# Attention scores in rings of three banks, a head at a time, with value products of two slots together, loads issued from ScalarE and a regrouped setup

### Which function is being tuned?

```python
mod = (silu(c) @ wmod).reshape(2, 6, 1, 512)
sa, ca, ga, sb, cb, gb = (mod[:, i] for i in range(6))
ga = sign(ga) * max(abs(ga), 0.25); gb = sign(gb) * max(abs(gb), 0.25)
h = layernorm(x) * (1 + ca) + sa
q, k, v = h @ wq.T, h @ wk.T, h @ wv.T          # 16 heads of 32; rotary on q and k
probs = softmax(where(causal, q @ k.T / sqrt(32), -inf))
x = x + ga * ((probs @ v) @ wo.T)
h = layernorm(x) * (1 + cb) + sb
x = x + gb * ((silu(h @ w_gate.T) * (h @ w_up.T)) @ w_down.T)
```

### What does the change do?

- In attention the 24 products for the maxima go through a ring of three banks, where it was two. The transposed scores are handed over by head, 512 columns at a time, through three banks; before, two heads at once through two wide tiles of two banks. ScalarE takes each slot's exponential in two halves.
- TensorE issues the value products of two slots together in every second slot; nothing in the slots between. The output of a pair is taken one slot later.
- The loads of q and k of pairs 1 to 15, and of the residual input, are issued from ScalarE's stream; before, from SyncE's.
- In the setup tiles 2 and 3 have buffers and banks of their own; VectorE modulates tiles 1 and 3, ScalarE 0 and 2; the two rotary tables are turned one after the other through one tile, with other work between; the order of the splits is changed.
- The wait for the last low parts before the feed-forward loop becomes one wait by chunk inside it.

```diff
-EVAC_AT = (5, 10)
+EVAC_AT = (6, 11)
 RECIP_AFTER, HIGH_AFTER = 2, 7
+RING, NW = 3, 3
...
+
+
+def batch(slot):
+    if slot == NSLOT:
+        return [slot - 1]
+    return [slot - 2, slot - 1] if slot % 2 and slot > 1 else [0] if slot == 1 else []
...
+        xn_first = [sb(f"xn_first{k}", D, F32, (20 + 2 * k) * KB) for k in range(2)]
+        h1_first = [sb(f"h1_first{k}", D, F32, (24 + 2 * k) * KB) for k in range(2)]
...
+        max_bank = [bank[2][:, :], bank[3][:, :], wide[0][:, 0:TC]]
+        exp_bank = [wide[1][:, 0:TC], wide[1][:, TC:2 * TC], wide[0][:, TC:2 * TC]]
...
-            return bank[2 + (NRING * pair + k) % 2]
+            return max_bank[(NRING * pair + k) % RING]
+
+        def ring_before(pair, k):
+
+            return NRING * pair + k - (2 if pair == 0 else RING) + 1
+
+        def xn_of(i):
+            return xn_first[i - 2] if i in (2, 3) else xn1[i % 2]
+
+        def h1_of(i):
+            return h1_first[i - 2] if i in (2, 3) else h1[i % 2]
+
+        def t_bank(i):
+            return bank[i] if i < 4 else bank[i % 2]
+
+        def by_act(i):
+
+            return 0 if i in (1, 3) else {0: 1, 2: 2}.get(i, i - 1)
...
+        def load_qk(eng, pair):
+
+            b, r = divmod(pair, GP)
+            gg, h = divmod(2 * r, H // 2)
+            for rows, parts in enumerate((slice(0, 4, 2), slice(0, 4, 3), slice(1, 3))):
+                src = qk_scr[b, gg, :, parts, h:h + 2, :].rearrange("d w u t -> d w (u t)")
+                dst = qk[pair % NV][rows * DH:(rows + 1) * DH, :].bitcast(F32).rearrange("p (w n) -> p w n", w=2)
+                eng.dma_start(dst, src).then_inc(qk_in[pair % NV], 16)
...
-                after(pe, h_done, i - 1)
+                if i == 5:
+                    pe.wait_ge(hv_done, 1)
+                elif i >= 4:
+                    pe.wait_ge(h_done, 1 if i == 4 else by_act(i - 2))
                 for f in range(NF):
-                    inst = nc.tensor.transpose(bank[i % 2][:, f * P:(f + 1) * P], xn1[i % 2][:, f * P:(f + 1) * P], ident[:, :])
+                    inst = nc.tensor.transpose(t_bank(i)[:, f * P:(f + 1) * P], xn_of(i)[:, f * P:(f + 1) * P], ident[:, :])
...
 
                 c, t = divmod(i, TPC)
+                if i < 2:
+                    pe.wait_ge((h_done, hv_done)[i], 2)
...
-                item = NRING * pair + k
-                after(pe, ring_read, item - 1)
+                after(pe, ring_read, ring_before(pair, k))
...
-                item = NRING * pair + NRING - 1
-                after(pe, ring_read, item - 1)
+                after(pe, ring_read, ring_before(pair, NRING - 1))
                 pe.wait_ge(m_step, 3 * (pair + 1))
                 c0 = (pair % 2) * 4 * NI
                 nc.tensor.matmul(ring_bank(pair, NRING - 1)[0:4 * NI, 0:P], m_cols[:, c0:c0 + 4 * NI], ident_r[:, :],
                                  start=True, stop=True).then_inc(m_turned, 1)
 
-            def score_t(slot):
+            def score_t(slot, u):
 
                 pair, j = divmod(slot, NS)
-                after(pe, exp_done, slot - 1)
-                if j == 0:
+                n = 2 * slot + u
+                after(pe, exp_done, n - NW + 1)
...
-                for u in range(2):
-                    c = u * TC
-                    for kt, q0, width in EXP_PIECES[j]:
...
+                c = 0
+                for kt, q0, width in EXP_PIECES[j]:
+                    k0 = (2 + u) * S + kt * P
+                    inst = nc.tensor.matmul(exp_bank[n % NW][:, c:c + width], tile[0:3 * DH + 2, k0:k0 + P],
+                                            tile[0:3 * DH + 2, u * S + q0:u * S + q0 + width], start=True, stop=True)
+                    c += width
...
                 pair, j = divmod(slot, NS)
-                pe.wait_ge(exp_done, slot + 1)
+                pe.wait_ge(exp_done, 2 * slot + 2)
...
-            for i in range(2):
-                transpose_xn(i)
-            pe.wait_ge(table_x, 2)
-            for tile, ps in ((cos_x, wide[0]), (sin_x, wide[1])):
+            def turn_table(tile, ps):
                 for t in range(NI):
                     for r in range(4):
                         inst = nc.tensor.matmul(ps[32 * r:32 * (r + 1), t * P:(t + 1) * P], tile[:, t * DH:(t + 1) * DH], ident[:, :],
                                                 start=True, stop=True)
                 inst.then_inc(table_t, 1)
-            pe.wait_ge(table_out, 2)
+
+            for i in range(2):
+                transpose_xn(i)
+            pe.wait_ge(table_x, 2)
+            turn_table(cos_x, wide[0])
+            for i in range(2, 4):
+                transpose_xn(i)
             mod_row_sums(1)
+            pe.wait_ge(table_out, 1)
+            turn_table(sin_x, wide[0])
             pe.wait_ge(sel_done, 1)
             mod_columns(1)
-            for i in range(2, 5):
-                transpose_xn(i)
+            transpose_xn(4)
+            pe.wait_ge(table_out, 2)
             pe.wait_ge(wqkv_hi_done, 2)
...
             pe.wait_ge(ring_read, NRING)
-            score_t(0)
+            score_t(0, 0)
+            score_t(0, 1)
             project_v(NT - 4)
             pe.wait_ge(qk_read, NQK)
-            score_t(1)
+            score_t(1, 0)
             project_v(NT - 3)
+            score_t(1, 1)
             for i in range(NT - 2, NT):
...
                 for item in items[0:1]:
                     score(*item)
                 if 0 < slot and slot + 1 < NSLOT:
-                    score_t(slot + 1)
+                    score_t(slot + 1, 0)
                 for item in items[1:2]:
                     score(*item)
-                if slot >= LAG:
-                    weigh_values(slot - LAG)
-                for item in items[2:]:
+                if 0 < slot and slot + 1 < NSLOT:
+                    score_t(slot + 1, 1)
+                for item in items[2:3]:
+                    score(*item)
+                for done in batch(slot):
+                    weigh_values(done)
+                for item in items[3:]:
                     score(*item)
...
@@ -714,19 +739,20 @@
                         v1, c1 = (n + 1) // NC % 2, (n + 1) % NC
                         if c1 == 0:
                             pe.wait_ge(w_gu_ready, jj * 2 + v + 2)
+                        else:
+                            pe.wait_ge(h2_lo_done, TPC * (c1 + 1))
                         gate_up(w + 1, v1, c1)
                     if c == 0:
...
-            pe.wait_ge(h2_lo_done, NT)
             pe.wait_ge(res_done, NT)
             with pe.Fori(0, NJ // 2 - 1) as jj:
...
-                b, u, c, t = i // NI, i % 2, i // TPC, i % TPC
+                b = i // NI
                 act.wait_ge(xn_t, i + 1)
-                after(act, lo_done, i - 1)
+                if i >= 4:
+                    act.wait_ge(lo_done, i - 3 if i < 6 else i - 1)
                 for f in range(NF):
-                    inst = nc.scalar.activation(h1[u][:, f * P:(f + 1) * P], bank[u][:, f * P:(f + 1) * P], ACT.Identity,
+                    inst = nc.scalar.activation(h1_of(i)[:, f * P:(f + 1) * P], t_bank(i)[:, f * P:(f + 1) * P], ACT.Identity,
                                                 bias=mod(SA, f, b), scale=mod(CA, f, b))
                 inst.then_inc(h_done, 1)
-                act.wait_ge(h_done, i + 1)
+                act.wait_ge(h_done, by_act(i))
+
+            def high_h(i):
+                c, t = i // TPC, i % TPC
                 after(act, v_mm, TPC * (c - 1))
                 dst = h1_hi[c % 2][:, :].rearrange("p (f n) -> p f n", f=NF)[:, :, t * P:(t + 1) * P]
-                nc.scalar.activation(dst, h1[u][:, :].rearrange("p (f n) -> p f n", f=NF), ACT.Copy).then_inc(hi_done, 1)
+                nc.scalar.activation(dst, h1_of(i)[:, :].rearrange("p (f n) -> p f n", f=NF), ACT.Copy).then_inc(hi_done, 1)
...
+            for i in range(4):
+                std_of(i % 2, i + 1)
+            take_table(0)
+            take_rows(1)
+            high_w(0)
+            take_table(1)
+            act.wait_ge(mod_done, 1)
+            modulate(0)
+            high_h(0)
+            act.wait_ge(hv_done, 1)
+            high_h(1)
+            high_w(1)
+            modulate(2)
+            high_h(2)
+            act.wait_ge(hv_done, 2)
+            high_h(3)
+            high_w(2)
...
             def exponentials(slot):
 
-                act.wait_ge(scores_t, slot + 1)
-                after(act, pv_done, slot - NPB + 1)
-                nc.scalar.activation(probs[slot % NPB][:, :], wide_of(slot)[:, :], ACT.Exp).then_inc(exp_done, 1)
+                for u in range(2):
+                    n = 2 * slot + u
+                    act.wait_ge(scores_t, n + 1)
+                    if u == 0:
+                        after(act, pv_done, slot - NPB + 1)
+                    nc.scalar.activation(probs[slot % NPB][:, u * TC:(u + 1) * TC], exp_bank[n % NW], ACT.Exp).then_inc(exp_done, 1)
...
             high_qk(NQK - 1)
+            act.wait_ge(qk_mm, NQK)
```

(93 more changed lines are left out.)

### What does the profiler show before the change?

How to read it: one execution, slowest core, us unless ns; L and a number is a source line. 1 busy time by engine, 2 the same in 40 slices (tenths; PEclk the granted TensorE clock), 3 DMA queues, 4 the chain that set the end, 5 groups by cost and what they waited for, 6 DMA issues and landing times.

```text
span 1171.9 us, 13824 instructions
## 1 busy us (share of the span) xinstructions
PE 1088.6 (93%) x4977; PEld 769.0 (66%) x4977; DVE 500.7 (43%) x1168; ACT 367.7 (31%) x560; POOL 418.6 (36%) x325
## 2 busy tenths in 40 slices
PE   4699998898998989989899899999999999999998
PEld 3577886343443434434378688888888888888886
DVE  1656774665565646656076122222222222222222
ACT  4444422344444535444557211111111111111110
POOL 1334433432222252222246643544435343445311
PEclk8799998999999979999899999999999999999999
DMA  8153546543336343360340101010101001010002
GB/s 331 53 202 113 169 152 177 116 97 89 83 71 138 74 109 80 73 136 25 97 148 2 54 1 55 1 54 0 54 0 54 0 0 54 0 54 1 1 36 108
DMA packets 33493, 89.58 MB, mean 76 GB/s; under 512 B 8208, under 2 KB 8992, under 8 KB 28448
## 3 DMA queue, kind: packets, MB, share of 16 engines
q1 hardware_dynamic: 33440, 88.90, 26.6%
HBM read 63.18 MB, written 21.11 MB: 72 GB/s over the span
## 4 chain that ended last, share of the span: by engine, by line
PE 74%; DMA 11%; POOL 5%; DVE 4%; ACT 3%; issue 3%; SPq 0%; DVEq 0%; POOLq 0%; ACTq 0%
PE wide L689 29%; PE bank L703 15%; PE bank L563 9%; PE wide L487 6%; PE bank L516 5%; DMA dens<-x_cols 5%; PE wide L540 4%; PE bank L501 3%; DMA o_rec<-rec_scr 2%; DMA wo_st<-wo_dram 1%; DMA wffn_st<-wffn_dram 1%; POOL h_lo L1235 1%; DMA qk_scr<-roped_lo 1%; DVE bank L974 1%; POOL o_lo L1207 1%
## 5 line engine op out<-in xcount | busy, mean ns | idle before, releaser
L821 ACT ACTIVATE probs<-wide 128x1024 f32<-128x1024 f32 x144 | 147.2, 1022 | 174.5 <-PE wide L540 174.3
L1272 POOL TENSOR_TENSOR hid_lo<-hidden,hid_hi 128x1024 fp32r<-128x1024 f32 x32 | 76.7, 2398 | 291.7 <-ACT hid_hi L885 291.7
L1103 DVE TENSOR_TENSOR hidden<-wide,hidden 128x512 f32<-128x512 f32 x64 | 44.2, 691 | 308.8 <-PE wide L689 299.9
L563 PE MATMUL bank<-probs,v_all 128*33 128x512 f32 (+3 forms) x768 | 157.8, 512 | 16.4 <-POOL probs L1183 15.4
L974 DVE CUSTOM_DVE_ANT_0 bank<-bank,mask 128x128 f32<-128x128 f32 x240 | 116.8, 502 | 82.1 <-PE bank L516 79.2
L516 PEld LDWEIGHTS bank<-qk 96*128 96x128 f32 x360 | 60.4, 190 | 137.7 <-DVE negmax_b L974 45.2
L516 PE MATMUL bank<-qk 96*128 96x128 f32 (+1 forms) x360 | 129.7, 407 | 21.1 <-DVE negmax_b L974 15.0
L881 ACT ACTIVATE hidden<-wide 128x512 f32<-128x512 f32 x64 | 38.2, 598 | 345.4 <-PE wide L689 345.4
L689 PE MATMUL wide<-h_hi,w_gu_hi 128*128 128x512 f32 x512 | 137.7, 391 | 4.6 <-POOL h_lo L1235 4.6
L689 PE MATMUL wide<-h_hi,w_gu_lo 128*128 128x512 f32 x512 | 137.7, 391 | 0.0
L689 PE MATMUL wide<-h_lo,w_gu_hi 128*128 128x512 f32 x512 | 137.1, 390 | 0.0
(11 more groups left out here) (126 smaller groups left out, 1330.5 us busy)
## 6 DMA issues: line engine op xcount, KB each, us to landing
qk<-qk_scr SPq DMA_DIRECT2D x48, 512.0 KB, 8.3
wffn_st<-wffn_dram SPq DMA_DIRECT2D x8, 1536.0 KB, 6.4
qk_scr<-roped_hi SPq DMA_DIRECT2D x32, 256.0 KB
qk_scr<-roped_lo SPq DMA_DIRECT2D x32, 256.0 KB
x_t<-x_dram SPq DMA_DIRECT2D x16, 256.0 KB, 5.6
wmod_sb<-wmod_b_dram SPq DMA_DIRECT2D x2, 2048.0 KB, 10.2
o_cols<-x_cols SPq DMA_DIRECT2D x64, 64.0 KB, 2.1
o_rec<-rec_scr SPq DMA_DIRECT2D x16, 256.0 KB
```

The source lines that it names most:

```text
L563: inst = nc.tensor.matmul(bank[half][64 * u:64 * u + DH + 1, q:q + width], v_all[:, v0:v0 + DH + 1], probs[slot % NPB][:, u * TC + c:u * T ...
L821: nc.scalar.activation(probs[slot % NPB][:, :], wide_of(slot)[:, :], ACT.Exp).then_inc(exp_done, 1)
L1103: nc.vector.tensor_tensor(hidden[:, seg], wide[1][:, seg], hidden[:, seg], ALU.mult).then_inc(gated, 1)
L1272: pool.tensor_tensor(hid_lo[p][:, :], hidden[:, :], hid_hi[p][:, :].bitcast(F32), ALU.subtract).then_inc(hid_lo_done, 1)
```

### How long did it take before?

| | |
|---|---|
| time, median of 3 (lowest to highest) | 1175.88 us (1175.43 to 1176.16) |
| profiled execution: time, span | 1173.68 us, 1171.9 us |
| mean granted TensorE clock | 0.973 of full |
| PE matmul busy | 1088.6 us (93%) |
| VectorE busy | 500.7 us (43%) |
| GpSimd busy | 418.6 us (36%) |
| ScalarE busy | 367.7 us (31%) |
| PE busy within 0 to 45 us | 18.22 us |
| PE busy within 400 to 500 us (attention) | 87.99 us |

### Faster or slower?

The kernel now needs 2.9% more time.

The changed kernel takes 1209.62 us (median of 4 runs, 1206.87 to 1209.91), beside 1175.66 us for the kernel before. The ratio is 1.0286, with a 95% interval of 1.0268 to 1.0304: slower by 34 us. The profiled execution spans 1208.1 us, at a mean granted clock of 0.938 where it was 0.973. One execution further down, the profiled one of the kernel before with its loads from ScalarE (1220.67 us; with it the median is 1206.68 us), was slower than its three fellows at a lower clock and is left out of that kernel's time.

A forecast was written before the change was run, and what follows sets the result against it. In attention TensorE works in order, never far behind its neighbours, so every wait of its stream was taken to move the end. Setup, stalls and grouping summed to 1175.9 - 4 - 15 - 10 = 1147 us, range 1128 to 1169.

The forecast's parts named there:

- Attention stalls: Attention: big loads issued by ScalarE and a third ring bank remove 15 of 25 us of TensorE's waits.
- Setup: Before the first projection: shared modulation, own buffers and banks for tiles, interleaved table turning save 4 us.
- Grouping: Attention's value products: seventy-two fewer groups, up to 17 us; counted 10 us as VectorE is leaned on harder.
- Nothing for the issues and the half exponentials on ScalarE: Attention: twice the exponentials at half size, three transfer issues per pair on ScalarE, 31% busy; 0 us on the path.
- The way to the other side: Attention: maxima burst, three exponential halves stall TensorE 0.7 us in 72 batches; 1195 us with ScalarE's issues; slower: 0.09.

The follow-up runs named there:

- both moves: Changed kernel with reciprocals read back before the row maxima are placed and ScalarE's q and k loads issued two slots later: 1158.1 us, ratio 0.9859 to the kernel before.

### Why was the prediction wrong?

The forecast was 1147 us (1128 to 1169), faster with a chance of 0.88; the kernel takes 1209.6 us and is 34 us slower.

**The main cause.** The change moved the 1.5 MB loads of q and k from SyncE's stream, where they stood behind the round trip of the softmax reciprocals through DRAM, to ScalarE's, where they leave about 2 us before it. The 8 KB write of the reciprocals then takes 7.8 us to land instead of 1.4, and GpSimd, which multiplies by them in order, holds up the masks and, through ScalarE, the exponentials that TensorE needs next. With the loads alone moved so in the kernel before, it took 1203.9 us where 1175.4 us was measured beside it; with the loads in the changed kernel issued two slots later, behind the write, 1165.3 us; with them back on SyncE behind the read-back, 1166.4 us. The second part of the mechanism: outputs are taken a slot later, and the second half's read-back thereby fell behind the placing of the row maxima in SyncE's stream, 9.6 us after its write in the group traced at 422 us. With only that order turned round the changed kernel took 1164.3 us; with both moves made, 1158.1 us, 1.4% faster than the kernel before. As either move alone gives 44 to 45 us and both 51.5, the two causes don't add up: either move seems to relieve the other stall too. That each stall delays the next half's transfers would explain it, but was not run. One more wait stands out in the changed kernel: 16.4 us of TensorE, once, behind GpSimd and a piece of the output weights that took 12.9 us to land. With the loads two slots later it is 7.3 us, with both moves 5.9 us.

**"Attention stalls: I count 15 of these 25 us as gone."** This is the step that failed. The 25 us were TensorE's waits for GpSimd's masks (13.3) and VectorE's maxima (11.7) between 290 and 700 us. The prediction saw that small transfers stood behind the big load on one queue, and took it that another queue would free them. The direct part held: TensorE's waits of up to 2.4 us for a maximum went, and VectorE's waits for the denominators fell from 1.6 to 3.1 us each to 0.3 to 0.9 us. But the load delays small transfers of the other queue too, and the order in one stream had protected the longest chain of them. The prediction priced the wait that it could see in the trace before, and not the one that this order prevented. TensorE's main waits in attention, for masks, exponentials and maxima, rose from 30 us (15.4 for masks, 15.0 for maxima) to 76 us (44.1 for masks; 27.1 and 4.6 for exponentials), between 200 and 660 us. Nor did the two moves bring the counted gain of 25 us (15 for stalls, 10 for grouping): with both, attention takes 370.8 us where it took 377.4, 6.6 us less. Setup and feed-forward part are 14.9 us shorter in that kernel, so that most of its lead over the kernel before comes from outside attention.

The Trainium skill, page "DMA: Bandwidth & Descriptors", section "Issuing engines are not separate DMA queues", says that DMAs from different engines run on the same 16 DMA engines and interleave, and that issuing from several saves only time on the sequencer. These traces agree: the write takes 7.8 us behind a load from ScalarE's queue, in the kernel before as in the changed one, and 1.4 us ahead of it.

**"Setup: I count 4 us."** Right in kind and too small: the first projection starts 8.4 us earlier (33.8 us after 42.2). The feed-forward part, where one wait for the last low parts became one by chunk, got no term. It is 5.8 us shorter, and TensorE's wait in the trace before is gone in the one after:

```profile
PE wide L689 <- POOL h_lo L1235: 4.6, 1, 4.6
```

**"Grouping: I count 10 us."** This was for 72 fewer groups of value products, each of which began with 0.24 us of issue. Where no stall stands it seems to hold. Two slots take 4.51 to 4.63 us by the starts of the value groups at 403.60, 408.11, 412.74 and 417.28 us, and 4.68 to 4.81 us before (400.40 to 405.08, 402.96 to 407.77); 0.17 us in 72 pairs of slots is 12 us, an estimate from these few intervals. The gain per group is not the one forecast, though: a group at 408 us begins after 0.33 us of issue, where it was 0.24, so that the gap grew while the groups were halved. The ring, the banks and the batches were not run apart, so that the 12 us would be theirs together.

**Nothing for the issues and the half exponentials on ScalarE.** Not refuted. ScalarE is busy 31% of the span in both kernels. Issuing the loads from ScalarE or SyncE in the same order differs by 1 us in the changed kernel. In the kernel before, with the loads on ScalarE two slots later, 8 us stay unexplained (1184.0 us against 1176.2).

**The way to the other side** that was named, 1195 us by TensorE standing still before each value batch because of three half banks and a burst of maxima, came near the measured time with the wrong cause. With banks and batches untouched, moving two transfers alone brings the changed kernel to 1158.1 us.

### What carries over to other kernels?

Moving a big load to another queue also takes it out of an order: list what stood before it in the old stream, and ask in the trace whether it still leaves first, above all a round trip through DRAM that an in-order engine waits for. When a stage is shifted by a slot, check each issuing stream for what now stands between two dependent transfers. Shifting a transfer by slots is a distance and not an order: with the loads two slots later one of them still left 0.2 us before a read-back, and TensorE waited 6.8 us. A wait on an engine with a third of its time busy (GpSimd here, 35%) can set the end, since it is the engine's order and not its load that passes the delay on.

### What did the runs show of the hardware?

- A stall costs more than its length. After TensorE's wait of 4.47 us that ended at 425.21, the group of 12 value matmuls took 3.63 us, where the same number took 1.92 us at 399.95. The windows of the changed kernel (stretch, then busy time and count by engine, granted clock, DMA share, GB/s):

```profile
420.70:425.20 4.50, 0.04 (x1) 0.00 (x0) 1.50 (x7) 1.16 (x3) 1.72 (x2) 0.93 0.25 73
425.20:430.40 5.20, 4.43 (x14) 1.46 (x15) 0.00 (x0) 2.03 (x4) 4.53 (x5) 0.50 0.04 15
430.40:434.90 4.50, 4.50 (x22) 2.68 (x22) 3.13 (x12) 2.20 (x4) 0.42 (x1) 0.89 0.10 27
```

  The clock was at its lower level, 1.2 GHz, for the 5 us after the idle stretch, and then rose. Over attention the same matmuls are busy for 341.4 us in the changed kernel and 323.5 us with both transfers moved: of the 52 us between the two, 34 are idle time and 18 busy time, at a mean clock of 0.85 against 0.93. That the 18 us are the clock's is argued, not shown: the kernel before is busy for 338.3 us at 0.96, so busy time depends on more than the clock.
- An 8 KB write to DRAM took 1.4 us (median) when it left ahead of the 1.5 MB load, and 7.8 to 8.2 us in six groups where the load had been issued on another queue 2.4 us before.
- A 256 KB read-back issued 0.2 us behind such a load kept GpSimd waiting until 13.65 us after its issue, where 5.60 us passed from issue to landing at 417.01 in the changed kernel.
- A 256 KB piece of the output weights, issued 1.75 us after such a load began to be issued on the other queue and 2.6 us after a 256 KB read-back on its own, took 12.87 us to land; the profile's median for these pieces is 3.5 us.
